# Mix stage: mixed arrays in two buffers, the next slice's products between this slice's tile products, decay input from PSUM by ScalarE

### What does this kernel compute?

```python
xx = shifted(x) - x
mix = x + xx * time_maa_x
lo = tanh(mix @ maa_w1.T).reshape(..., 4, 32)
lo = einsum('btgk,gkc->gbtc', lo, maa_w2)
xrg, xwa, xk, xv = x[None] + xx[None] * (lo + time_maa)     # the four mixed arrays
r = xrg @ Wr.T
g = tanh(xrg @ gate_w1.T) @ gate_w2
k = xk @ Wk.T
v = xv @ Wv.T
w2 = tanh(xwa @ decay_w1.T) @ decay_w2
w = -softplus(-(time_decay + w2)) - 0.5                     # a log-sigmoid less 0.5
kk = k + tanh(xk @ kkk_w1.T) @ kkk_w2                       # then each head is normalised
a = sigmoid(time_aaaaa + xwa @ aaa_w1.T @ aaa_w2)
ma = sigmoid(time_misc_a + xwa @ ma_w1.T @ ma_w2)
mk = sigmoid(time_misc_k + xk @ mk_w1.T @ mk_w2)
k = (k * ma + k * a * (1 - ma)) * exp(w * mk)
b = -kk * a
```

### What does the change do?

`xm` gets a second buffer, in memory that the last stage uses later (`raw`). TensorE's order becomes: running sums of slice s-1, first low-rank product of s+1, tile 0 of s, low-rank products of groups 0 to 2 of s+1, tile 1 of s, group 3 and the hidden layers of s+1. The running sums move to PSUM banks 3 and 4, those of `ps_za` and `ps_mm`. ScalarE writes the absolute value and the negated negative part of the decay input straight from PSUM, where it made a copy from which VectorE computed absolute value and minimum; the sigmoid of the absolute value moves behind the tiles. VectorE's order changes, and the shift runs two slices ahead. GpSimd multiplies q as soon as its factor is there, then b and a, and k last. All loops over slices are written out.

```diff
-        xm = sb("xm", [P, 4, KC, SL])
+        spare = [raw[:].rearrange("p k f -> p (k f)") for raw in c.raw]
+        xm = [sb("xm", [P, 4, KC, SL])[:], spare[0].rearrange("p (g c n) -> p g c n", g=4, c=KC)]
...
-        zd = sb("zd", [P, 2, ST, E])
-        az = sb("az", [P, ST, E])
-        mn = sb("mn", [P, ST, E])
+        az, neg = (spare[1].rearrange("p (w b t e) -> p w b t e", w=2, b=2, t=ST)[:, w] for w in range(2))
         k2 = sb("k2", [P, ST, E])
-        ls = sb("ls", [P, ST, E])
+        sig, ls = sb("sig", [P, ST, E]), sb("ls", [P, ST, E])
...
-        ps_cum = [ps[:, b, :].rearrange("p (t e) -> p t e", t=ST) for b in (6, 7)]
+        ps_cum = [ps[:, b, :].rearrange("p (t e) -> p t e", t=ST) for b in (3, 4)]
...
 
+                pool.wait_ge(cum_ready, s + 1)
+                wait(pool, scan_out[par], STORE * half)
+                pool.tensor_tensor(scan[:, par, :, SCAN_Q, :], q_raw[:, par], cum[:, 0], ALU.mult).then_inc(q_scaled, 1)
+                pool.wait_ge(wm_ready, s + 1)
+                pool.tensor_tensor(scan[:, par, :, SCAN_B, :], b_raw[:], cum[:, 1], ALU.mult)
+                pool.tensor_tensor(scan[:, par, :, SCAN_A, :], kk[:, par], cum[:, 2], ALU.mult)
                 pool.wait_ge(k3_ready, s + 1)
-                wait(pool, scan_out[par], STORE * half)
-                pool.tensor_tensor(scan[:, par, :, SCAN_Q, :], q_raw[:, par], cum[:, 0], ALU.mult)
-                pool.tensor_tensor(scan[:, par, :, SCAN_K, :], k2[:], cum[:, 1], ALU.mult)
-                pool.tensor_tensor(scan[:, par, :, SCAN_B, :], b_raw[:], cum[:, 1], ALU.mult)
-                pool.tensor_tensor(scan[:, par, :, SCAN_A, :], kk[:, par], cum[:, 2], ALU.mult).then_inc(scan_ready, 1)
-
-            for s in range(2):
-                products(s, 0, s)
-            with pool.Fori(1, SLICES // 2) as i:
-                for par in range(2):
-                    products(2 * i + par, i, par)
+                pool.tensor_tensor(scan[:, par, :, SCAN_K, :], k2[:], cum[:, 1], ALU.mult).then_inc(scan_ready, 1)
+
+            for s in range(SLICES):
+                products(s, s // 2, s % 2)
...
-            def chan(s, half, par):
+            def low1(s):
                 pe.wait_ge(mix_ready, s + 1)
                 wait(pe, hb_act, s)
                 for k in range(KC):
                     last = pe.matmul(ps_lo1[:, 0, :], maa_w1[:, k, :], mix[:, k, :], start=(k == 0), stop=(k == KC - 1))
                 last.then_inc(lo1_done, 1)
+
+            def low2(s, groups):
                 pe.wait_ge(lo1_act, s + 1)
-
-                for g, (free, count) in enumerate(((xm_ready, 4 * s), (hag_act, s), (None, 0), (xm_ready, 4 * s + 1))):
-                    if g < 2:
-                        wait(pe, cum_read, s - 1)
-                    if free is not None:
-                        wait(pe, free, count)
+                for g in groups:
+                    if g == 0:
+                        wait(pe, xm_ready, 4 * s)
+                    if g == 1:
+                        wait(pe, hag_act, s)
+                    if g == 3:
+                        pe.wait_ge(xm_ready, 4 * s + 1)
                     for k in range(KC):
                         last = pe.matmul(ps_lo2[g][:, k, :], maa_w2[32 * g:32 * g + 32, k * P:(k + 1) * P],
                                          lo1[32 * g:32 * g + 32, :], start=True, stop=True)
                     last.then_inc(lo2_done, 1)
+
+            def hidden(s):
                 pe.wait_ge(xm_ready, 4 * s + 2)
                 for k in range(KC):
-                    pe.matmul(ps_hag[:, 0, :], w_a1[:, k, :], xm[:, 1, k, :], start=(k == 0), stop=(k == KC - 1))
+                    pe.matmul(ps_hag[:, 0, :], w_a1[:, k, :], xm[s % 2][:, 1, k, :], start=(k == 0), stop=(k == KC - 1))
...
-            def turn(s, half, par, has_prev=True, has_next=True):
-                tiles(s)
-                if has_prev:
-                    cumulate(s - 1, 1 - par)
-                if has_next:
-                    chan(s + 1, half + par, 1 - par)
+            def tile(s, t):
+                j = ST * s + t
+                tok = slice(t * P, (t + 1) * P)
...
+                wait(pe, z_read, j)
+                if t == 0:
+                    wait(pe, cum_read, s)
...
             pe.wait_ge(w_in, 16 * len(MIX_WEIGHTS))
             pe.wait_ge(tri_set, 5)
-            def last():
-                pe.wait_ge(cum_read, SLICES - 1)
-                cumulate(SLICES - 1, 1)
-
-            slices(pe, lambda: chan(0, 0, 0), turn, last)
+            low1(0)
+            low2(0, range(4))
+            hidden(0)
+            for s in range(SLICES):
+                if s >= 1:
+                    cumulate(s - 1, (s - 1) % 2)
+                if s < LAST:
+                    low1(s + 1)
+                tile(s, 0)
+                if s < LAST:
+                    low2(s + 1, range(3))
+                tile(s, 1)
+                if s < LAST:
+                    low2(s + 1, (3,))
+                    hidden(s + 1)
+            cumulate(LAST, LAST % 2)
...
                 wait(act, wide_done, s - 1)
-                wait(act, scan_ready, s - 1)
...
+                    act.activation(az[:, par, t, :], ps_za[:, 0:E], ACT.Abs, bias=0.0)
+                    act.activation(neg[:, par, t, :], ps_za[:, 0:E], ACT.Relu, scale=-1.0, bias=0.0)
                     act.activation(za_sig[:, par, t].rearrange("p m e -> p (m e)"), ps_za, ACT.Sigmoid, bias=0.0)
                     act.activation(mam_k[:, par, t].rearrange("p m e -> p (m e)"), ps_mm, ACT.Sigmoid, bias=0.0).then_inc(z_read, 1)
 
-            def sig_az(s):
-                act.wait_ge(az_ready, s + 1)
-                act.activation(az[:], az[:], ACT.Sigmoid, bias=0.0).then_inc(act_link, 1)
+            def sig_az(s, par):
+                act.wait_ge(z_read, ST * (s + 1))
+                act.activation(sig[:], az[:, par], ACT.Sigmoid, bias=0.0).then_inc(act_link, 1)
 
             def copy_sums(s):
                 act.wait_ge(cum_done, s + 1)
+                wait(act, decay_ready, s)
                 for w in range(2):
                     last = act.copy(sums[:, w], ps_cum[w])
                 last.then_inc(cum_read, 1)
@@ -704,40 +696,37 @@
             def wide(s):
                 chain.done += 1
                 act.wait_ge(act_link, chain.turns + chain.done)
-                act.activation(ls[:], az[:], ACT.Ln, bias=0.0).then_inc(ls_ready, 1)
+                wait(act, wm_ready, s)
+                act.activation(ls[:], sig[:], ACT.Ln, bias=0.0).then_inc(ls_ready, 1)
 
                 act.wait_ge(cum_read, s + 1)
                 wait(act, scan_ready, s)
                 act.activation(cum[:, 0], sums[:, 0], ACT.Exp, scale=-RATE, bias=0.0)
                 act.activation(cum[:, 1], sums[:, 0], ACT.Exp, scale=RATE, bias=0.0)
-                act.activation(cum[:, 2], sums[:, 1], ACT.Exp, scale=-RATE, bias=0.0)
+                act.activation(cum[:, 2], sums[:, 1], ACT.Exp, scale=-RATE, bias=0.0).then_inc(cum_ready, 1)
                 act.wait_ge(wm_ready, s + 1)
                 act.activation(wm[:], wm[:], ACT.Exp, bias=0.0).then_inc(decay_ready, 1)
 
-            def turn(s, half, par, has_prev=True, has_next=True):
-                if has_prev:
-                    sig_az(s - 1)
-                tiles(s, half, par)
-                if has_prev:
+            act.wait_ge(w_in, 16 * len(MIX_WEIGHTS))
+            lows(0)
+            hiddens(0)
+            for s in range(SLICES):
+                if s >= 1:
                     copy_sums(s - 1)
-                if has_next:
+                if s < LAST:
                     lows(s + 1)
-                if has_prev:
+                if s == LAST:
+                    sig_az(s - 1, (s - 1) % 2)
                     wide(s - 1)
-                if has_next:
+                tiles(s, s // 2, s % 2)
+                if 1 <= s < LAST:
+                    sig_az(s - 1, (s - 1) % 2)
+                    wide(s - 1)
+                if s < LAST:
                     hiddens(s + 1)
-
-            def first():
-                lows(0)
-                hiddens(0)
-
-            def last():
-                sig_az(SLICES - 1)
-                copy_sums(SLICES - 1)
-                wide(SLICES - 1)
-
-            act.wait_ge(w_in, 16 * len(MIX_WEIGHTS))
-            slices(act, first, turn, last, chain, 2)
+            sig_az(LAST, LAST % 2)
+            copy_sums(LAST)
+            wide(LAST)
 
         @block.vector
         def _(dve):
...
                 dve.wait_ge(kv_read, ST * (s + 1))
                 wait(dve, scan_ready, s - 1)
                 dve.tensor_tensor(kk[:, par], ps_kkk.rearrange("p (t e) -> p t e", t=ST), k_raw[:, par], ALU.add).then_inc(kk_ready, 1)
-
-            def log_sigmoid(s, par):
-
-                dve.wait_ge(z_read, ST * (s + 1))
-                dve.scalar_tensor_tensor(out=az[:], in0=zd[:, par], scalar=-1.0, in1=zd[:, par],
```

(161 more changed lines are left out.)

### Where does the old version spend its time?

The page is one execution under the profiler, slowest core; times in us unless marked ns, Lnnn a source line. Parts: engine busy times, 40 slices in busy tenths (PEclk is TensorE's granted clock), DMA queues, the critical chain, the costliest instruction groups (busy, mean ns, idle before and its releaser), DMA issues. The chain is left out here.

```text
span 1365.3 us, 17325 instructions
## 1 busy us (share of the span) xinstructions
PE 1067.6 (78%) x4544; PEld 756.6 (55%) x4544; DVE 958.8 (70%) x2052; ACT 389.6 (29%) x793; POOL 568.8 (42%) x613
## 2 busy tenths in 40 slices
PE   7999994888788257777777743742699999999994
PEld 6888883555455122222222212532588888888884
DVE  1666766579899859999999977868555445544531
ACT  2333331255655500000000002320434444444431
POOL 0000000011123279999999966623933233233321
PEclk9999996788888689999999985655899999999997
DMA  3232222001111173202232014110454334333112
GB/s 104 74 92 85 75 86 72 8 20 66 38 38 42 66 110 47 36 15 42 46 46 46 8 27 175 61 47 0 174 155 120 81 71 117 101 85 85 32 24 74
DMA packets 108387, 91.87 MB, mean 67 GB/s; under 512 B 55396, under 2 KB 100072, under 8 KB 108200
## 3 DMA queue, kind: packets, MB, share of 16 engines
q1 hardware_dynamic: 91944, 78.54, 20.5%
q0 software_dynamic: 7680, 10.49, 4.6%
q10 hardware_dynamic: 8704, 2.10, 1.0%
HBM read 68.83 MB, written 24.38 MB: 68 GB/s over the span
## 5 line engine op out<-in xcount | busy, mean ns | idle before, releaser
L1758 PE MATMUL ps_ffn<-ffn_w,ffn_xT 128*128 x960 | 236.4, 396 | 5.5 <-DVE ffn_xT L1851 5.5
L1758 PEld LDWEIGHTS ps_ffn<-ffn_w,ffn_xT 128*128 128x128 f32 x960 | 177.1, 190 | 43.5 <-issue 6.2
L1000 PE MATMUL ps_scan<-scan_outer,ident 128*128 128x512 f32 x256 | 137.4, 618 | 76.2 <-DVE scan_outer L1012 76.2
L1030 DVE TENSOR_TENSOR scan_prod<-ps_scan,scan_vec 128x1024 f32<-128x1024 f32 x128 | 155.4, 1214 | 2.5 <-PE ps_scan L1000 2.2
L1857 DVE TENSOR_TENSOR ffn_hid_f<-ps_ffn,ffn_silu 128x512 f32<-128x512 f32 x80 | 55.3, 691 | 128.6 <-PE ps_ffn L1758 76.0
L997 PE MATMUL ps_scan<-scan_kv,ident 128*128 128x512 f32 x256 | 131.1, 594 | 0.9 <-POOL scan_kv L954 0.9
L1000 PEld LDWEIGHTS ps_scan<-scan_outer,ident 128*128 128x128 f32 x256 | 43.4, 189 | 159.5 <-DVE scan_outer L1012 143.5
L954 POOL TENSOR_TENSOR scan_kv<-scan_vec 128x1024 f32<-128x1024 f32 x64 | 128.8, 2014 | 0.9 <-DMA scan_vec<-scan_rows 0.6
L1778 PE MATMUL ps_ffn<-ffn_w,ffn_hid 128*128 x320 | 122.7, 417 | 3.2 <-DVE ffn_hid L1861 2.3
L1369 ACT ACTIVATE out_sq<-out_yc 128x512 f32<-128x512 f32 x8 | 5.0, 630 | 364.5 <-DVE out_yc L1414 364.5
L1707 POOL TENSOR_TENSOR ffn_words<-ident 128x1 f32<-128x1 f32 x40 | 7.6, 190 | 235.8 <-DVE ffn_y_out L1867 230.3
(11 more groups left out here) (354 smaller groups left out, 2240.6 us busy)
## 6 DMA issues: line engine op xcount, KB each, us to landing
raw<-in_w SPq DMA_DIRECT2D x27, 1024.0 KB, 5.3
scan_vec<-scan_rows SPq DMA_DIRECT2D x28, 320.0 KB, 7.4
tok_xT_in<-in_xT SPq DMA_DIRECT2D x32, 256.0 KB, 2.8
tok_x_in<-in_x SPq DMA_DIRECT2D x32, 256.0 KB, 2.7
scan_rows<-mix_scan SPq DMA_DIRECT2D x8, 768.0 KB, 3.6
scan_rows<-mix_v_raw SPq DMA_DIRECT2D x8, 256.0 KB, 2.1
scan_rows<-mix_scan SPq DMA_DIRECT2D x8, 256.0 KB, 2.2
y_rows<-scan_y ACTq DMA_DIRECT2D x32, 64.0 KB, 4.9
```

What stands on the lines that cost most here:

```text
L1000: pe.matmul(ps[:, h, :], c.ident[:], outer[:, h, :], start=False, stop=True, skip_group_check=True).then_inc(added[h], 1)
L1030: dve.tensor_tensor(prod[:, tau % 4, h].rearrange("p m (i e) -> p m i e", e=GC), state, vecs, ALU.mult).then_inc(prod_ready[h], 1)
L1758: last = pe.matmul(ps_up[:, s % 2, m, :], xT[:, t % 2, a, k, :], w13[:, bass.ds(slots[t], 1), m, b, k, h * HN:(h + 1) * HN].rearrange("p o ...
```

### What were the times without the change?

| | |
|---|---|
| median of three runs | 1362.61 us |
| the profiled execution's own time | 1367.04 us |
| its span | 1365.3 us |
| VectorE busy, 332.00 to 442.50 us (four slices of the mix stage) | 101.25 of 110.50 us |
| TensorE busy in the same stretch | 90.88 us, granted clock 0.88 |
| ScalarE busy | 63.09 us |
| GpSimd busy | 26.67 us |

### What was predicted before the run?

VectorE was taken to set the mix stage's pace, afterwards nearly balanced with a ring through TensorE and ScalarE. Six steady steps give 14 us, the first step perhaps 2, the last about even: 1362.6 - 16 = 1346.6, or 1346 us; range 1337 to 1355.

### What happened to the run time?

Run time went down by 1.1%.

| | before | after |
|---|---|---|
| median | 1363.06 us (4 runs, 1360.78 to 1363.87) | 1346.78 us (4 runs, 1345.5 to 1350.8) |
| ratio after/before | | 0.9885, 95% interval 0.9858 to 0.9913 |
| the profiled execution's own time | 1367.04 us | 1347.46 us |
| its span | 1365.3 us | 1345.7 us |
| mix stage: first shift to first read of the scan | 233.09 to 486.89: 253.8 us | 230.74 to 472.27: 241.5 us |

The kernel is 16.3 us faster by the medians. Of the 19.6 us between the two profiled spans, 12.3 us lie in the mix stage, 2.3 us ahead of it and 5.0 us behind it.

A forecast was written before the change was run, and what follows sets the result against it.

The forecast's parts named there:

- six steady steps: Mix stage: a slice should take about 25.1 us, 2.35 less than before; six such steps give 14 us.
- the start: First step of the mix stage: its next low-rank part now lies between its tile products, giving perhaps 2 us more.
- the end: Last step: ScalarE's wide part stands before the tiles, about even with the dropped operations.
- VectorE sets the pace: Mix stage, 27.46 us a slice: VectorE hardly idle; two log-sigmoid operations, about 3.1 us, leave it, about 24.4 us remain.
- The ring after the change: TensorE and ScalarE in the new order: two tile products, low-rank products, ScalarE's reading, sigmoid, Ln, exponentials, hidden activations: 25.1 us.
- Contention: VectorE beside GpSimd: GpSimd's four products still run, now partly beside the shift and the bonus, which may be stretched instead.
- The way to a slower kernel: Mix stage: ring handoffs and contention add up, ScalarE waits for VectorE's decay exponent; 28.5 us a slice, 1369 us; slower: 0.05.

### Why was the prediction right in the number and wrong in the mechanism?

The forecast was 1346 us and the measured median is 1346.78 us. That match is luck. The sum behind it was 14 us from six steady steps, 2 us from the start and nothing from the end. The traces show 1.1 us from five steady steps, 1.3 us from the start and 9.9 us from the end, 12.3 us in the mix stage in all. The largest term was 13 us too large, the end was put at nothing, and part of the measured difference lies outside the mix stage, which the forecast did not touch: the errors cancelled.

**The main cause.** The kernel is faster by the new order of the engines, and the part of it that can't be left out is that the next slice's low-rank products stand between the two tile products of this slice, which the second buffer for the mixed arrays allows. With the whole new order and the decay input left on VectorE the kernel took 1348.33 us, 0.9874 of the time before, not told from the changed kernel's 0.9885. Moving the decay input to ScalarE alone, in the old order, gave 1362.35 us (0.9989, not told from no change). With only the low-rank products moved back behind both tiles, everything else of the change kept, the kernel took 1364.29 us (0.9994). So the order carries the gain, and the decay input adds nothing that these runs can measure. The kernel with the products moved back had the second buffer and the written-out loops too, so neither gives the gain by itself. Its trace also shows how the parts work together: without the products between the tiles, the way from the values of slice 6 to the scan was still 7.0 us shorter than before the change, but five steady steps took 145.5 us, where they took 137.3 before and 136.2 in the changed kernel. So the other orders already shorten a slice's way through the stage, which is won once, and the products between the tiles keep the steady step from growing for it.

**"VectorE sets the pace" was wrong.** VectorE was busy for about 25 of the 27.46 us step before, which looks like a bound. But TensorE's tiles, running sums, low-rank products, the mixes, the hidden layers and their activations followed one another in a closed ring of the same length. With only the two operations of 3.1 us together taken from VectorE, the step got shorter by 0.1 us. Both chains were nearly equal, and shortening one was worth nothing. TensorE's and VectorE's timelines before show the ring:

```profile
343.08 1.27 PE L601 MATMUL ps_mix<-mix_lo,mix_maa_w 32*128 32x256 f32 x12 [0.67 <-ACT mix_lo L664]
345.89 1.13 PE L601 MATMUL ps_mix<-mix_lo,mix_maa_w 32*128 32x256 f32 x4 [1.55 <-DVE mix_xm L771]
349.62 2.07 PE L606 MATMUL ps_mix<-mix_xm,mix_w_a 128*128 128x256 f32 x4 [2.60 <-DVE mix_xm L771]
```

```profile
344.24 0.88 DVE L768 SCALAR_TENSOR_TENSOR mix_xm_tmp<-ps_mix,mix_maa,mix_xx 128x256 f32<-128x256 f32 x2 [0.48 <-PE ps_mix L601]
```

VectorE waited 0.48 us for TensorE's low-rank products before the first mix, and TensorE then waited 1.55 and 2.60 us for the mixes. The 0.48 us were the sign that VectorE was not the bound, and they were passed over.

**The ring after the change was listed rightly but for one link, and priced too low.** The prediction summed tile products, low-rank products and ScalarE's work of a slice at 25.1 us; the measured step is 27.2 us. It used durations of busy stretches. In the new order TensorE idles 4.43 us before the first low-rank product, and the products behind the idle stretch ran at 1.2 GHz instead of 2.4 (granted clock 0.50 over the 6.0 us behind it): the low-rank product took 1.87 us to the next start instead of the sum's 1.0, tile 0 took 7.95 us instead of its 6.2 us, and the granted clock over four steps was 0.87. The link that was not listed is VectorE's: the low-rank product started 0.7 us behind the hidden activations, because it waited for the end of VectorE's shift. The rest of the ring took about 1.1 us less than summed. With nine useless products put in the idle stretch the clock was granted in full, tile 0 took 5.85 us, the step 25.4 us, and the kernel 1338.63 us. That is near the 25.1 us of the prediction, but not by its sum: tile 0 is then 0.35 us below the 6.2 us summed, and VectorE is busy 96.37 of 101.60 us. The Trainium skill, "TensorE: Matmul & The Clock Gate", section "What's actually happening", says that the array's clock passes a gate set by how busy the engine has been recently; the traces agree (0.87 with the idle stretch and 1.00 without it).

**Contention moved, as the prediction feared, onto the ring.** The two removed operations had stood beside GpSimd's products and lasted 1.75 and 1.49 us, where undisturbed they take 0.68 and 0.42. After the change the pair of operations that ends the shift, and that TensorE waits for, took 2.85 us instead of 0.88 and the next product 1.75 instead of 0.69, 3.0 us more in all. So of the 3.1 us removed, only about 1 us was work: VectorE's busy time fell from 25.1 to 24.2 us a slice. The rest came back on other operations, and VectorE sat idle 1.61 us for the logarithm on top. With GpSimd held back until the shift was done, the pair lasted 0.88 us and the kernel took 1340.7 us, 6 us less. The Trainium skill, "GPSIMD Engine Reference", section "1. Specifications", lists the interfaces to on-chip memory as shared with VectorE, with contention for VectorE's operations that read two inputs there or run in a 2-port perf mode; these traces agree in part. One product with two inputs, of `mix_t` and `mix_k`, took 0.69 us although GpSimd started a product 0.04 us behind it. The removed operation with one input was stretched too (1.49 us instead of 0.42); whether it ran in such a mode, the trace doesn't show.

**The way to a slower kernel did not come.** It needed steps of 28.5 us; handoffs, contention and clock together left 27.2 us, 0.2 us under the step before.

**The end was taken as even, and most of the gain shows there.** From the values of slice 6 to the first read of the scan it took 66.8 us before and 56.9 us after. The special order of the last turn accounts for 1.9 us: without it that stretch was 58.8 us. Leaving the decay input on VectorE lengthened it by 3.2 us. Of the 9.9 us, 6.7 are not peculiar to the last turns: in every slice the scaled arrays of the slice before go out about 6.7 us sooner behind the values (15.7 us instead of 22.4), and that is gained once for the whole stage. With the low-rank products moved back behind both tiles it was 17.3 us at slice 6 and 19.3 us in the slices before it, and with the decay input alone on ScalarE 22.2 us at slice 6. So a good part of it comes from the other orders; which of them, those of ScalarE and VectorE or that GpSimd takes k last, no run tells apart. With the last turn like the others the values of slice 7 came 22.9 us behind those of slice 6, not 27.1, since TensorE had most of the last low-rank part behind it. These are differences of single traces that need not add up.

**What stays open.** The medians differ by 16.3 us and the mix stages of the profiled executions by 12.3. Behind the mix stage the changed kernel's trace has 873.4 us and the five made from it 873.3 to 874.3 us, while the kernel before has 878.4 us and the one with the old order and loop 876.4 us. Code behind the stage is the same. Whether the written-out loops or chance did it was not tested. With the decay input on VectorE the steady steps were 1.0 us shorter (131.3 / 5) than the changed kernel's, because the lower clock ended sooner behind TensorE's idle stretch (tile 0 took 5.5 us less in five turns); why it ended sooner is open. So is what the filled idle stretch and the held-back GpSimd would give together.

### What carries over to other kernels?

When two engines' chains have nearly the same length, a high busy share names neither as the bound: walk the ring of waits once around in the timeline, and count the first and last turns separately, since a reordering may leave the steady step as it is and still shorten the way of a slice through the stage, which is gained once. Cut the stage at two kinds of stores before saying where such a gain lies. A ring's price must include the idle stretch that it leaves on TensorE, because here what came behind that stretch ran at the lower clock. When an operation that stood beside GpSimd is taken from VectorE, only its undisturbed duration may be saved (here about 1 of 3.1 us), and what the contention hits next should not be what TensorE waits for.

### What did the runs show of the hardware that was not expected?

- Nine products of no use (4.05 us a step) made the kernel 8 us faster, by holding the clock at 2.4 GHz: granted clock 1.00 against 0.87.
- The same idle stretch did not always cost the same. In the changed kernel TensorE idled 4.42 or 4.43 us in each of five turns, and tile 0 behind it took 7.83 to 7.98 us. With GpSimd held back it idled 3.88 or 3.89 us in each, and tile 0 took 6.34 to 8.00 us. At the full clock it took 5.85 us.
- Operations of VectorE of 128x512 elements beside GpSimd took from 0.69 us, as undisturbed, up to 1.75 us; the changed kernel had both, one directly behind the other.
